# A reordered attention loop: two output banks, P transposed in two banks, LayerNorm steps on another engine

**Profile.** How to read it: one execution, slowest core, us unless ns; L and a number is a source line. 1 busy time by engine, 2 the same in 40 slices (tenths; PEclk the granted TensorE clock), 3 DMA queues, 4 the chain that set the end, 5 groups by cost and what they waited for, 6 DMA issues and landing times.

```text
span 371.2 us, 9904 instructions
## 1 busy us (share of the span) xinstructions
PE 317.5 (86%) x2824; PEld 249.3 (67%) x2825; DVE 269.7 (73%) x723; ACT 218.1 (59%) x847; POOL 154.4 (42%) x136
## 2 busy tenths in 40 slices
PE   4999997988889998998783079999999989999980
PEld 4897765666667876776672066776767767768750
DVE  2799656789898888888866938999975564656642
ACT  1358569995958886877732347776744444344320
POOL 8061022334434443553522404264645463646552
PEclk9999999999999999999997569999999999999997
DMA  6940420340404110000117485767622222221110
GB/s 204 363 144 1 141 87 2 128 129 29 143 29 144 41 34 29 28 28 28 43 45 252 151 280 172 246 212 260 201 72 58 65 57 63 59 66 36 47 38 1
DMA packets 27821, 38.56 MB, mean 104 GB/s; under 512 B 3145, under 2 KB 23717, under 8 KB 27653
## 3 DMA queue, kind: packets, MB, share of 16 engines
q1 hardware_dynamic: 22245, 30.94, 25.7%
q0 software_dynamic: 2016, 4.63, 3.6%
q10 hardware_dynamic: 3520, 2.49, 2.3%
HBM read 32.62 MB, written 6.34 MB: 105 GB/s over the span
## 4 chain that ended last, share of the span: by engine, by line
PE 61%; ACT 13%; DVE 12%; issue 5%; DMA 4%; POOL 2%; SPq 0%; ACTq 0%; DVEq 0%; POOLq 0%
PE ps L907 18%; PE ps L919 15%; ACT WALL L645 8%; PE ps L843 8%; PE ps L809 6%; PE ps L822 3%; DVE ptl L1108 2%; PE ps L762 2%; PE ps L779 2%; PE ps L742 2%; DMA stage<-in_L_ffn_w_dram 2%; ACT WALL L395 2%; DMA WALL<-in_L_xattn_Wk_dram 1%; PE ps L882 1%; POOL WALL L564 1%
## 5 line engine op out<-in xcount | busy, mean ns | idle before, releaser
L907 PE MATMUL ps<-fxh,WALL 128*128 128x128 f16 x736 | 95.0, 223 | 2.9 <-issue 1.5
L645 ACT ACTIVATE WALL<-ps,nb 128x77 f32<-128x77 f32 x256 | 79.1, 368 | 27.7 <-DVE nb L1035 23.5
L709 ACT ACTIVATE hid<-ps,b1c 128x128 f32<-128x128 f32 x184 | 52.6, 371 | 58.0 <-PE ps L907 57.5
L907 PEld LDWEIGHTS ps<-fxh,WALL 128*128 x736 | 66.1, 99 | 26.8 <-issue 6.8
L582 POOL TENSOR_TENSOR hl<-hid,hh 128x1024 f16<-128x1024 f32 x23 | 50.3, 2187 | 77.1 <-DVE hh L1193 77.1
L907 PE MATMUL ps<-fxl,WALL 128*128 128x128 f16 x368 | 73.8, 222 | 0.0
L919 PE MATMUL ps<-WALL,hh 128*128 x184 | 69.4, 381 | 1.8 <-DVE yo L1179 1.8
L564 POOL TENSOR_TENSOR WALL<-WALL,rz 128x1232 f32<-128x1232 f32 x16 | 36.1, 2255 | 66.5 <-DVE rz L1094 66.5
L645 ACT ACTIVATION_READ_ACCUMULATOR WALL<-ps,nb 128x1 f32 x256 | 62.7, 250 | 0.0
L919 PE MATMUL ps<-WALL,hl 128*128 x184 | 49.8, 273 | 0.0
L809 PE MATMUL ps<-WALL,xth 128*128 128x462 f16 (+1 forms) x192 | 48.5, 336 | 0.4 <-ACT WALL L645 0.4
(11 more groups left out here) (145 smaller groups left out, 586.7 us busy)
## 6 DMA issues: line engine op xcount, KB each, us to landing
stage<-in_L_ffn_w_dram SPq DMA_DIRECT2D x16, 1024.0 KB, 5.4
ra<-rowbuf SPq DMA_DIRECT2D x23, 130.0 KB
rb<-rowbuf SPq DMA_DIRECT2D x23, 130.0 KB, 2.2
WALL<-in_x_dram SPq DMA_DIRECT2D x4, 512.0 KB, 10.8
xr<-in_x_dram ACTq DMA_DIRECT2D x16, 128.0 KB, 2.1
WALL<-in_L_xattn_Wq_dram SPq DMA_DIRECT2D x1, 1024.0 KB, 9.7
WALL<-in_L_xattn_Wv_dram SPq DMA_DIRECT2D x1, 1024.0 KB, 10.9
WALL<-in_L_xattn_Wo_dram SPq DMA_DIRECT2D x1, 1024.0 KB, 12.2
```

The lines of the kernel that those rows point to most:

```text
L645: ins = act.activation(probs[:, par, h * KEYS:(h + 1) * KEYS], S[g][:, (h - h0) * KEYS:(h - h0 + 1) * KEYS], ACT.Exp, bias=nb[:, h:h + 1], ...
L709: ins = act.activation(hid[:, par, cc, :], ps[2 + 2 * par + g][:, c * P:(c + 1) * P], ACT.Gelu, bias=b1c[:, bass.ds(e * FC + cc, 1)], scal ...
L907: ins = pe.matmul(dst, part_of(e_in, q * WE + k * F + c * P, P), r[:, par, k, :], start=(k == 0 and i == 0), stop=(k == DK - 1 and i == 2))
```

**Starting point.**

| | us |
|---|---|
| time, median of 3 (range) | 372.08 (371.9 to 374.27) |
| span of the profiled execution | 371.2 |
| TensorE matmul busy | 317.5 (86%) |
| VectorE busy | 269.7 (73%) |
| ScalarE busy | 218.1 (59%) |
| POOL busy | 154.4 (42%) |

**Computes.**

```python
# x [2,1024,256], ctx [2,77,256], ind [2,77]
q = layernorm(x) @ Wq; k = ctx @ Wk; v = ctx @ Wv           # 16 heads of 64
p = softmax(q k^T / 8) * ind
x = x + tanh(g_xattn) * (p v) @ Wo
y = layernorm(x)
expert = argmax(y @ wr + br)                                # 8 experts
x = x + tanh(g_ffn) * (gelu(y @ w1[expert] + b1[expert]) @ w2[expert] + b2[expert])
```

**Modification.**

- Output of P times VW alternates between two PSUM banks (ps5, ps6); the router's rank product sits in the same two.
- P transposed uses two banks: groups 0 and 2 share ps3, group 1 has ps4. TensorE transposes group 2 between groups 1 and 2 of P times VW.
- ScalarE copies groups 0 and 1 between the exponentials of the next tile's head groups, not behind them; VectorE subtracts groups 0 and 1 ahead of the softmax reciprocal, group 2 last.
- Of the second LayerNorm, variance plus eps, the row ids, -mean*rstd and the normalized tile move from VectorE to POOL, which did the power already.
- The loop of steps 8 to 15 is unrolled. Weight pieces 4 and 5 are converted in steps 8 to 13, not in the tail and after it.

```diff
-        PT = ps[3:6]
-        O = ps[6]
+        PT = [ps[3], ps[4], ps[3]]
+        O = ps[5:7]
...
-        HIGH_AT = {1: 0, 2: 1, 3: 2, 5: 3, 16: 4, 17: 5}
-        LOW_AT = {2: (0, 0, 1), 3: (1, 0, 1), 4: (2, 0, 2), 5: (2, 1, 2), 6: (3, 0, 2), 7: (3, 1, 2), 17: (4, 0, 1)}
+        HIGH_AT = {1: 0, 2: 1, 3: 2, 5: 3, 8: 4, 11: 5}
+        LOW_AT = {2: (0, 0, 1), 3: (1, 0, 1), 4: (2, 0, 2), 5: (2, 1, 2), 6: (3, 0, 2), 7: (3, 1, 2),
+                  9: (4, 0, 2), 10: (4, 1, 2), 12: (5, 0, 2), 13: (5, 1, 2)}
...
@@ POOL, body(s, quad)
                 if has(s, 3):
-                    pool.wait_ge(s_ve, s - 3 + 1)
-                    pool.tensor_tensor(row[:, (quad + 1) % ROWS, D:D + 1], ve2[:, :], nhalf[:, 0:1], ALU.pow)\
-                        .then_inc(s_rs, 1)
+                    t, r, mean = s - 3, (quad + 1) % ROWS, mv2[:, 1 - par, :]
+                    pool.wait_ge(s_ag, t + 1)
+                    pool.tensor_scalar(ve2[:, :], mean[:, 1:2], EPS, None, ALU.add).then_inc(s_ve, 1)
+                    pool.tensor_scalar(row[:, r, D + 2:D + 3], row[:, r, D + 2:D + 3], float(ROWS // B * P), None,
+                                       ALU.add).then_inc(ids_ok, 1)
+                    pool.wait_ge(s_ve, t + 1)
+                    pool.tensor_tensor(row[:, r, D:D + 1], ve2[:, :], nhalf[:, 0:1], ALU.pow).then_inc(s_rs, 1)
+                    pool.wait_ge(s_rs, t + 1)
+                    pool.tensor_scalar(row[:, r, D + 1:D + 2], mean[:, 0:1], row[:, r, D:D + 1], -1.0,
+                                       ALU.mult, ALU.mult).then_inc(s_nr, 1)
+                    wait(pool, s_t2, t)
+                    pool.wait_ge(s_nr, t + 1)
+                    pool.tensor_scalar(xn2[:, :], row[:, r, 0:D], row[:, r, D:D + 1], row[:, r, D + 1:D + 2],
+                                       ALU.mult, ALU.add).then_inc(s_xn, 1)
...
@@ ScalarE
+            def copied(s, g):
+                if has(s, 1):
+                    t, (c0, n) = s - 1, PTB[g]
+                    if g == 0:
+                        wait(act, s_pv, t - 1)
+                    act.wait_ge(s_pt, NB * t + g + 1)
+                    act.activation(pth[:, t % 2, c0:c0 + n, :].rearrange("p c m -> p (c m)"),
+                                   PT[g][:, 0:n * P], ACT.Copy, scale=SC_P).then_inc(s_ph, 1)
...
+                        if g < NB - 1:
+                            copied(s, g)
...
-                if has(s, 1):
-                    t = s - 1
-                    wait(act, s_pv, t - 1)
-                    for g, (c0, n) in enumerate(PTB):
-                        act.wait_ge(s_pt, NB * t + g + 1)
-                        act.activation(pth[:, 1 - par, c0:c0 + n, :].rearrange("p c m -> p (c m)"),
-                                       PT[g][:, 0:n * P], ACT.Copy, scale=SC_P).then_inc(s_ph, 1)
+                copied(s, NB - 1)
...
@@ TensorE
+            def transposed(s, g):
+                if has(s, 1):
+                    t, (c0, n) = s - 1, PTB[g]
+                    if g == 0:
+                        pe.wait_ge(s_nm, t + 1)
+                    wait(pe, s_pl, NB * t if g == 0 else NB * (t - 1) + 2 if g == 1 else NB * t + 1)
+                    for i in range(n):
+                        c = c0 + i
+                        ins = pe.transpose(PT[g][:, i * P:(i + 1) * P], probs[:, t % 2, c * P:(c + 1) * P],
+                                           ident[:, :])
+                    ins.then_inc(s_pt, 1)
...
+                for g in range(NB - 1):
+                    transposed(s, g)
...
-                    wait(pe, s_x2, t)
+                    wait(pe, s_x2, t - 1)
+                    wait(pe, s_rk, t - 2)
                     pb = par
                     for g, (c0, n) in enumerate(PTB):
+                        if g == NB - 1:
+                            transposed(s, g)
                         pe.wait_ge(s_pl, NB * t + g + 1)
...
@@ VectorE
+                def rest(g):
+                    if has(s, 1):
+                        t, (c0, n) = s - 1, PTB[g]
+                        dve.wait_ge(s_ph, NB * t + g + 1)
+                        dve.scalar_tensor_tensor(ptl[:, other, c0:c0 + n, :].rearrange("p c m -> p (c m)"),
+                                                 PT[g][:, 0:n * P], SC_P,
+                                                 pth[:, other, c0:c0 + n, :].rearrange("p c m -> p (c m)"),
+                                                 ALU.mult, ALU.subtract).then_inc(s_pl, 1)
+                for g in range(NB - 1):
+                    rest(g)
                 if has(s, 0):
                     dve.wait_ge(s_ex, NB * (s + 1))
                     dve.reciprocal(rz[:, par, :], z[:, par, :]).then_inc(s_rz, 1)
...
+                rest(NB - 1)
```

More of the change, by code:

```diff
@@ L124, in gated_cross_attention_then_routed_ffn @@
         bst = sb("bst", [P, 6], F32)
-        mv2 = sb("mv2", [P, 2], F32)
+        mv2 = sb("mv2", [P, 2, 2], F32)
         ve2 = sb("ve2", [P, 1], F32)
@@ L203, in gated_cross_attention_then_routed_ffn @@
         S = ps[0:NB]
-        PT = ps[3:6]
-        O = ps[6]
+        PT = [ps[3], ps[4], ps[3]]
+        O = ps[5:7]
         R = ps[7]
-        RT, RS, RP = R[:, 0:D], R[:, D:D + NE], O[:, D:D + NE]
+        RT, RS = R[:, 0:D], R[:, D:D + NE]
+        RP = [O[i][:, D:D + NE] for i in range(2)]
         CPB = 4
@@ L315, in gated_cross_attention_then_routed_ffn, with steps @@
         LAG = 4
[L316 to L323, removed]
+        def steps(body):
+            for s in range(T + LAG):
                 body(s, s % ROWS)
@@ L330, in vw_parts @@
         def vw_parts(s):
-            return [(B - 1, i, i, ps[6 + i % 2]) for i in VW_STEPS.get(s, ())] if isinstance(s, int) else []
+            return [(B - 1, i, i, ps[6 + i % 2]) for i in VW_STEPS.get(s, ())]
         def vw_at(i, b):
@@ L336, in has @@
         def has(s, lag):
-            return not isinstance(s, int) or 0 <= s - lag < T
+            return 0 <= s - lag < T
         FPEEL = 12
@@ L566, in body @@
                 if has(s, 4):
+                    pool.wait_ge(ids_ok, s - 4 + 1)
                     wait_apart(pool, s_po, s - 4 + 1)
@@ L569, in body @@
                                             row[:, quad, :], None).then_inc(row_free[quad], 16)
-            steps(pool, body)
+            steps(body)
             pool.wait_ge(pads_ok, 2)
@@ L652, in body @@
                             act.activation(vw_at(i, b)[0], bank[:, :], ACT.Copy).then_inc(vw_hi, 1)
+                        if g < NB - 1:
+                            copied(s, g)
+                else:
+                    for g in range(NB - 1):
+                        copied(s, g)
                 if has(s, 2):
@@ L655, in body @@
                     wait(act, s_x2, t - 1)
[L656 to L661, removed]
-                if has(s, 1):
-                    t = s - 1
-                    wait(act, s_pv, t - 1)
-                    for g, (c0, n) in enumerate(PTB):
-                        act.wait_ge(s_pt, NB * t + g + 1)
-                        act.activation(pth[:, 1 - par, c0:c0 + n, :].rearrange("p c m -> p (c m)"),
-                                       PT[g][:, 0:n * P], ACT.Copy, scale=SC_P).then_inc(s_ph, 1)
-                if isinstance(s, int) and s in HIGH_AT and s < T:
-                    high_of_piece(HIGH_AT[s])
+                    act.dma_start(xr[:, par, :], x[par, (t // 2) * P:(t // 2 + 1) * P, :]).then_inc(ld_xr[par], 16)
+                copied(s, NB - 1)
                 if has(s, 3):
@@ L674, in body @@
                     act.activation(xt2[:, :, :].rearrange("p k m -> p (k m)"), RT, ACT.Copy).then_inc(s_tc, 1)
-                if isinstance(s, int) and s in HIGH_AT and s >= T:
+                if s in HIGH_AT:
                     high_of_piece(HIGH_AT[s])
-            steps(act, body)
+            steps(body)
             act.wait_ge(pad0, 1)
@@ L800, in body @@
                 if has(s, 0):
-                    xs = bass.ds(s * P, P)
+                    xs = slice(s * P, (s + 1) * P)
                     for g, (h0, nh) in enumerate(BANKS):
@@ L811, in body @@
                         ins.then_inc(s_sc, 1)
-                if isinstance(s, int) and s == 0:
+                if s == 0:
                     for bank in range(NB, 8):
                         emptied(pe, last_fill[bank])
[L815 to L824, removed]
+                for g in range(NB - 1):
+                    transposed(s, g)
                 for b, i, n, bank in vw_parts(s):
@@ L832, in body @@
                     ins.then_inc(vw_full, 1)
+                if not has(s, 2):
+                    transposed(s, NB - 1)
                 if has(s, 2):
                     t = s - 2
-                    if isinstance(s, int) and s <= B + 1:
+                    if s <= B + 1:
                         pe.wait_ge(vw_lo, VWF)
-                    wait(pe, s_x2, t)
+                    wait(pe, s_x2, t - 1)
+                    wait(pe, s_rk, t - 2)
                     pb = par
```

(30 more changed lines are left out.)

**After the run.** The edit cost 3.2% of the run time.

The changed kernel takes 383.77 us (median of 4 runs, 382.84 to 384.55) against 371.99 us: ratio 1.032, 95% interval 1.027 to 1.036, slower. The prediction was 367.8 us with a range of 363.5 to 372.5.

The account below looks back on a forecast made before the run. The prediction took TensorE, about 8.15 us a settled step, as close to the bound in the attention loop. It summed 372.1 - 3 (loop) + 1 (weight pieces) - 2 (tail) = 368, predicting 367.8 us, range 363.5 to 372.5.

Parts of the forecast that it names:

- one-output-bank wait (5.2 us): In the attention loop, P times VW's wait for VectorE's residual add, 5.2 us in all, removed by the second output bank.
- perhaps 1 us there: In steps 8 to 13, the moved weight pieces 4 and 5 add ScalarE and VectorE work, costing perhaps 1 us.
- The loop mx, exponentials, ptl, mx stays near 7.9 us: Softmax loop: fewer subtractions behind the last exponential (1.6 to 0.4 us) offset its delay by two copies (1.1 us).
- I give the loop 3 us: Attention loop, 41 to about 200 us: a gain of 3 us, mostly before 113 us.
- the mean, 8.56 us: Length of each of steps 8 to 15 before the change, from 59.9 us over seven steps; at most some 3 us winnable.
- TensorE's 8.15: TensorE's work in a settled attention step: scores, router, transposes, P times VW and small things, about 8.15 us.
- the strongest way to a slower kernel: POOL's LayerNorm chain, about 2.7 us to xn: if 0.7 us late in each of 13 steps, about 377 us.
- five LayerNorm steps: LayerNorm work VectorE loses per step: 0.15 + 0.13 + 0.15 + 0.41 us and waits, about 0.85 us.
- About 2 us are won in the tail: Between the last two LayerNorms, the 2.20 us low half at 194.39 goes, winning about 2 us.

**Why the prediction was wrong.**

**Main cause.** The changed kernel is 11.8 us slower, and 8.1 of them hang on the banks: with three banks for P transposed and one output bank put back into it, and TensorE's order of transposes that goes with them, and nothing else, it took 375.70 instead of 383.77 us. (No run put back the P bank or the output bank alone; the wait that vanished is the P bank's.) P is transposed in three groups of columns (0, 1, 2), and groups 0 and 2 now share a bank. So TensorE can transpose group 2 only after VectorE has subtracted group 0, which sits behind the routing work and the weight pieces of VectorE's step: 15 waits, 14.2 us, in the middle of P times VW. That acts twice. TensorE's own cycle through VectorE grows above 9 us (9.3 in a step with a weight piece), and its rank product, which routing needs, comes so late that one of the two small VectorE operations that end the routing (seen or pos) starts after POOL's multiply of P and stands until that ends: up to 2.2 us for an operation of 0.16. Such a step is called blocked; it lasts 9.8 us against 8.76 for a free one. In the changed kernel 8 of the 11 steps from 85 us on are blocked, against none with the banks put back. Moving the rank work out from under the multiply gave 5.5 us of it back (378.22 us); the steps with a weight piece stay at 9.1 to 9.4 us there. I had not seen this wait: I read the removal of the one-output-bank wait (5.2 us) from the profile, and not what the third bank had been paying for.

**The weight pieces have a part in it: "perhaps 1 us there" was too small.** The eight blocked steps are exactly the eight in which VectorE also makes the low half of a weight piece (1.22 us), ahead of the subtraction for which TensorE waits; steps without one stay at 8.76 us. Four of them (9, 10, 12, 13) hold a piece only because the change moved pieces 4 and 5 there. At 1.07 us a blocked step that is an estimate of 4.3 us for the move, with two banks; with three banks and the pieces where they are no step is blocked. So in these traces the blocks of the changed kernel need both, the two P banks and a piece; that the pieces take part is read from the steps, and no run moved them alone.

**"The loop mx, exponentials, ptl, mx stays near 7.9 us": mis-sized.** It is 8.76 us. I weighed the two copies that now delay the reciprocal (1.1 us in my sum, just under 1 us in the trace) against two subtractions (1.2 us) that no longer follow it. But those subtractions read PSUM and ran beside POOL's multiply, and what comes behind them, nb (the negated maximum with which the next tile's exponentials start), did not end before the multiply had ended. In the kernel before nb came just at that end (2.69 us behind the reciprocal, the multiply ending at 2.59). In the new order it is ready at 1.39 us and waits: 1.23 us for 0.17 us of work. The freed time is lost to the wait and the copies are paid in full. The sum that fits: from the reciprocal to the end of nb 2.62 us, then 6.14 us of exponentials with two copies to the next reciprocal, 8.76 in all; in the kernel before it was 2.86 + 5.08 = 7.94. The 8.76 us are above the 8.15 us of work that TensorE has in a step. With the order alone changed in the kernel before, settled steps were 8.68 us and the time 376.69 us, 4.2 us slower: 3.0 of them in the first four intervals, since later the blocked steps that vanished paid for the longer ones. With the multiply halved in the changed kernel, it took 370.65 us.

The Trainium skill, SBUF — State Buffer, section "Who interferes with whom", names a mechanism for the stall: VectorE's second port pair is the one that GpSimd (POOL) uses, whoever issues first has it for the whole instruction, and the other blocks fully. It says that a VectorE operation contends for it with two SBUF inputs or in a two-port mode, which tensor_scalar can enter, and not with at most one SBUF input outside these modes. The traces agree: seen and pos (two SBUF inputs) stretch to as much as 2.24 us and nb (a tensor_scalar from SBUF) to 1.23 us, and all end with the multiply, while ptl (the subtraction that makes P's low half, 0.42 us) and mx (the maximum of the scores, 0.63 us), each with an input from PSUM, do not stretch.

**"I give the loop 3 us", and the blocked steps.** The kernel before had four blocked steps of 10 us among free ones of 7.9: I took the mean, 8.56 us, for something near TensorE's 8.15 and did not ask why the sequence was uneven. Its softmax loop through VectorE (7.94) is faster than TensorE (8.15), so the reciprocal creeps ahead of the rank product until one step is blocked. The trace of the kernel before shows the drift: the first matmul of the rank product ends 0.22 us ahead of the reciprocal at 122.25 us, 0.01 ahead at 130.20 and 0.21 behind at 138.14, which is blocked; then 0.35 ahead, 0.02 and 0.23 behind, and blocked again. Where the softmax step is longer than TensorE's cycle (8.68 us with the order alone changed, 8.75 with the banks put back) none is blocked; where TensorE's cycle is longer (8.15 against 7.94 before; over 9 us in the changed kernel's steps with a weight piece) some are. No run varied one of the two lengths alone.

**LayerNorm on POOL: not the danger I named, nor a plain gain.** I took its lateness at TensorE as the strongest way to a slower kernel, at 377 us. In the changed kernel the small steps put back on VectorE cost 3.3 us more (387.04 us); TensorE waited for xn twice, 1.7 us. But with banks and order both as before, LayerNorm on POOL, the moved weight pieces and the unrolled loop together took 378.08 us, 5.9 us over the kernel before, with late xn at the head of blocked steps. Of the 5.9 us between the two profiles 2.9 are there at the last reciprocal and 2.6 more at the row tables. By the trace the blocks come from LayerNorm and the pieces together, though no run parts the two: POOL's one-element multiply in the LayerNorm takes 0.27 us by itself and 1.2 us while VectorE makes a weight piece's low half, four of the five blocks follow such a multiply of the step before (the first follows a POOL addition of 2.24 us), and TensorE waits four times, 3.0 us, for xn. How much of the 5.9 us is LayerNorm's, how much the pieces' and how much the unrolling's is open. (I counted five LayerNorm steps taken from VectorE; it is the four that my sum lists, 0.84 us.)

**"About 2 us are won in the tail": not won.** The 2.2 us low half left the tail, but from the last reciprocal to the row tables it is 22.5 us in both kernels. The trace parts it at the residual adds of the last two tiles. Between these two, where the low half stood, 1.3 us were won (4.39 against 5.66), not 2.2. From the last one to the row tables 0.9 us were lost (8.63 against 7.69) to POOL's longer LayerNorm chain, which also queues behind POOL's row scatter (1.09 us); with LayerNorm back on VectorE it was 7.65. From the reciprocal to the first of them 0.35 us were lost (9.47 against 9.12). There TensorE has a granted clock of 0.50 (1.2 GHz) from 194.7 to 196.8 us, after it was busy 2.0 of 4.7 us, and eight transposes take 1.97 us; in the kernel before ten took 1.31 us at a clock of 1.00 (2.4 GHz), and there it had been busy 2.8 of 4.7 us.

**The sums do not add part by part.** The order alone cost 4.2 us, and everything but order and banks 5.9 us; both together cost only 3.5 us (375.70). There TensorE still waits six times, 3.2 us, for xn, but the softmax step is longer than its cycle, the rank product is ready 1.1 to 1.5 us ahead of the reciprocal (from 113 us on), and no step is blocked. Only with the two P banks on top are 11.8 us reached.

**What to carry to other kernels.**

When a loop runs a long POOL operation on SBUF, put down what VectorE issues during it. Here the operations that read PSUM (ptl, mx) ran beside it at their usual length, and the small ones on SBUF (seen, pos, nb) lasted until POOL's ended. Work that is free in that place should stay there: taking it out only made nb wait, and put its ScalarE counterpart on the path. Before a PSUM bank is taken for one wait, write the new wait that its old user gets, with the place of the releasing operation in its engine's queue, and with everything that the same change puts ahead of it there, as the weight pieces here. And two step lengths in one settled loop are a stall that is only sometimes hit: look at single steps before taking a mean.

**What the runs showed of the hardware.**

- A VectorE operation on two SBUF inputs (pos) that started 0.02 us before a POOL multiply took its 0.16 us; started 0.02 us after it, it took 2.24 us. Whole steps differ by 1.07 us (2.1 us in the old order) by that.
- VectorE operations that read PSUM kept their time beside the same multiply (ptl 0.42 us, mx 0.63 us).
- The stall goes both ways: POOL's one-element multiply took 1.20 us beside VectorE's 1.22 us subtraction of a weight piece from 103.88 us, and 0.27 us in the tail (209.17 us), where VectorE made none.
